# Indices of all fetched rows resident, staged slots placed by ScalarE, and transposing copies with neighbouring words innermost

**Profiler page.** The page is one execution under the profiler, slowest core; times in us unless marked ns, Lnnn a source line. Parts: engine busy times, 40 slices in busy tenths (PEclk is TensorE's granted clock), DMA queues, the critical chain, the costliest instruction groups (busy, mean ns, idle before and its releaser), DMA issues.

```text
span 436.0 us, 7181 instructions
## 1 busy us (share of the span) xinstructions
PE 359.6 (82%) x2661; PEld 336.7 (77%) x2661; DVE 292.4 (67%) x673; ACT 190.3 (44%) x360; POOL 303.3 (70%) x315
## 2 busy tenths in 40 slices
PE   0067579999799979799789989699799979789787
PEld 0056579889699968699689978699698969689676
DVE  3168869967966796387956886387966796256322
ACT  2025327358154635238144634228163725435081
POOL 6777637777777777777777777777777777777200
PEclk9997889999999999899999999899999999979899
DMA  4654526373164225522263225512163222212100
GB/s 108 120 175 158 153 67 185 108 112 83 51 100 105 56 55 93 110 53 61 56 117 85 62 55 83 117 49 67 53 113 94 57 55 68 55 50 54 36 2 1
DMA packets 24134, 35.72 MB, mean 82 GB/s; under 512 B 7858, under 2 KB 17690, under 8 KB 24100
## 3 DMA queue, kind: packets, MB, share of 16 engines
q0 software_dynamic: 9856, 20.20, 23.1%
q1 hardware_dynamic: 14244, 15.06, 11.9%
HBM read 35.24 MB, written 0.01 MB: 81 GB/s over the span
## 4 chain that ended last, share of the span: by engine, by line
POOL 32%; PE 24%; DMA 17%; issue 11%; DVE 7%; ACT 5%; SPq 3%; POOLq 0%; DVEq 0%; ACTq 0%
POOL rows L337 31%; DMA rows<-tbl,idx 9%; PE gram_ps L390 9%; DMA feat<-tbl 8%; PE pick_ps L413 7%; ACT gram L810 4%; DVE onehot L625 4%; PE mlp_ps L445 2%; PE turn_ps L375 2%; SPq L241 2%; PE mlp_ps L426 2%; DVE feat L658 1%; PE pick_ps L445 1%; POOL late_rows L337 1%; PE mlp_ps L428 1%
## 5 line engine op out<-in xcount | busy, mean ns | idle before, releaser
L337 POOL DMA_INDIRECT rows<-tbl,idx x304 | 298.7, 983 | 101.9 <-issue 87.8
L810 ACT ACTIVATE gram<-gram_ps 27x216 f32<-27x216 f32 x256 | 140.6, 549 | 111.1 <-PE gram_ps L390 108.4
L413 PE MATMUL pick_ps<-onehot,parts 125*128 125x256 f32 x864 | 121.6, 297 | 32.3 <-DVE onehot L625 17.9
L413 PEld LDWEIGHTS pick_ps<-onehot,parts 125*128 125x128 f32 x864 | 111.8, 202 | 37.3 <-issue 24.3
L625 DVE TENSOR_SCALAR onehot<-ids_b,row_id 125x256 fp32r<-125x256 int32 x432 | 131.8, 377 | 10.1 <-DMA ids_b<-ids_selected 10.1
L658 DVE COPY feat<-turn_ps 128x512 f32<-128x512 f32 (+1 forms) x90 | 75.5, 859 | 85.2 <-PE turn_ps L375 84.8
L390 PE MATMUL gram_ps<-feat 128*123 128x108 f32 x1024 | 122.1, 275 | 3.7 <-ACT gram L810 1.8
L390 PEld LDWEIGHTS gram_ps<-feat 128*123 128x123 f32 x1024 | 117.9, 191 | 7.0 <-ACT gram L810 2.5
L375 PE MATMUL turn_ps<-ident,rows 128*128 128x128 f32 x304 | 50.5, 283 | 36.2 <-DMA rows<-tbl,idx 29.1
L375 PEld LDWEIGHTS turn_ps<-ident,rows 128*128 128x128 f32 x304 | 37.2, 146 | 41.7 <-issue 21.4
L824 ACT ACTIVATE staged<-pick_ps 128x256 f32<-128x256 f32 x54 | 20.6, 382 | 58.1 <-PE pick_ps L413 57.5
(11 more groups left out here) (38 smaller groups left out, 116.4 us busy)
## 6 DMA issues: line engine op xcount, KB each, us to landing
ids_b<-ids_selected SPq DMA_DIRECT2D x8, 875.0 KB
rows<-tbl,idx POOLq DMA_INDIRECT x304, 3.0
feat<-tbl SPq DMA_DIRECT2D x7, 500.0 KB
staged<-dense_t SPq DMA_DIRECT2D x8, 128.0 KB, 2.4
zt<-dense_t SPq DMA_DIRECT2D x8, 128.0 KB, 2.3
w1z<-w_pairs SPq DMA_DIRECT2D x3, 234.0 KB
w1ab<-w_dense SPq DMA_DIRECT2D x2, 256.0 KB
w2s<-w SPq DMA_DIRECT2D x2, 256.0 KB, 2.8
```

The lines of the kernel that those rows point to most:

```text
L337: pool.indirect_dma_start(to, None, tables[table], bass.IndirectOffsetOnAxis(ap=idx[:, u, n:n + 1], axis=0))\
L413: m = pe.matmul(pick_ps, parts[:, o, q, c * D:(c + 1) * D], onehot[:, o % RING, c, :], start=(c == 0 and q == 0), stop=(c == CHUNKS - 1 an ...
L810: t = act.activation(gram[q, u, :, c * GB:(c + 1) * GB].rearrange("p g j -> p j g"), blocks[q, :, s * F:(s + 1) * F], ACT.Copy)
```

**Timings so far.**

| what | value |
|---|---|
| time, median of 3 runs | 437.93 us (435.21 to 438.33) |
| profiled execution, its own time | 437.81 us |
| span of the profile | 436.0 us |
| TensorE busy (matmuls) | 359.6 us, 82% |
| GpSimd busy | 303.3 us, 70% |
| VectorE busy | 292.4 us, 67% |
| ScalarE busy | 190.3 us, 44% |
| 304 fetches into `rows` | 298.7 us busy, 983 ns each |
| idle ahead of these fetches | 101.9 us, 87.8 us of it "issue" |
| one-hot, VectorE, x432 | 131.8 us, 377 ns each |
| turned copies, VectorE, 128x512 words, x60 | 62.6 us, 1044 ns each |
| gram copies, ScalarE, 27x216 words, x256 | 140.6 us, 549 ns each |
| copies of `staged`, VectorE, x16 | 16.5 us, 1033 ns each |

**Task.**

```python
combined = jnp.concatenate([dense_output[:, None, :], embeddings], axis=1)   # (2048, 27, 128)
interactions = jnp.einsum('bfd,bgd->bfg', combined, combined)
iu, ju = jnp.triu_indices(27, k=1)
z = jnp.concatenate([dense_output, interactions[:, iu, ju]], axis=1)
h = jnp.concatenate([z, r_dense_output], axis=1)                             # (2048, 607)
h = jnp.maximum(h @ W_top1 + b_top1, 0.0)                                    # 512 wide
h = jnp.maximum(h @ W_top2 + b_top2, 0.0)                                    # 256 wide
y = h @ W_top3
```

**Modification.** The indices of all sixteen tiles are held in one buffer, loaded by two DMAs at the start, so that neither GpSimd nor the queue of SyncE waits for an index load later. The copy of the staged slots into `feat` moves from VectorE to ScalarE, with other places in the order: the first of a pair behind the picks, the second behind the first gram copies. The copies into `gram` and `feat` (turned, late and staged) go over the same words, but the innermost loop now writes neighbouring words and reads with a stride; before it read neighbouring words and wrote with a stride of 32 words. Two semaphores that only counted passages go.

```diff
@@ -138,7 +138,7 @@
         b2s = sb("b2s", [P, H2], F32)
         parts = sb("parts", [CR, NS, PARTS, ROW], F32R)
-        idx = sb("idx", [P, 2, NF + NL], I32)
+        idx = sb("idx", [P, 2 * NP, NF + NL], I32)
         late_rows = sb("late_rows", [P, 2, NL, D], F32)
         rows = sb("rows", [P, 2, NF, D], F32)
         ids_b = sb("ids_b", [CR, 2, NS, N], I32)
...
@@ -181,8 +181,6 @@
         y_out = sem("y_out")
-        pool_passed = sem("pool_passed")
-        sp_passed = sem("sp_passed")
...
@@ -222,9 +220,8 @@
         @block.sync
         def _(sp):
-            def load_ids(i, u):
-                sp.dma_start(idx[:, u, :], ids_fetched[bass.ds(i * N + u * P, P), :])\
-                    .then_inc(ids_in[u], 16)
+            def load_ids(k, tiles):
+                sp.dma_start(idx[:, tiles, :], ids_fetched[:, tiles, :]).then_inc(ids_in[k], 16)
             def load_ids_b(i):
                 sp.dma_start(ids_b[:, i % 2, :, :], ids_selected[:, bass.ds(i * N, N)]
@@ -241,11 +238,11 @@
                 sp.dma_start(tables_s[o % STAGES], tables[SELECTED[o]].rearrange("(r c) d -> r (c d)", c=CHUNKS))\
                     .then_inc(table_in[o], 16)
-            load_ids(0, 0)
+            load_ids(0, slice(0, 1))
+            load_ids(1, slice(1, 2 * NP))
             load_table(0)
             load_ids_b(0)
             load_table(1)
-            load_ids(0, 1)
             for o in range(2, STAGES):
                 load_table(o)
             load_dense(0)
@@ -255,30 +252,17 @@
                 load_table(o)
             load_ids_b(1)
-            last_group = 16 * (GROUPS[-1][1] - GROUPS[-1][0])
-
-            def next_ids(i, u):
-
-                sp.wait_ge(rows_in[u][NG - 1], i * last_group + last_group)
-                sp.sem_inc(sp_passed, 1)
-                load_ids(i + 1, u)
-
             def next_dense(i):
                 sp.wait_ge(staged_taken, i * 2 + 2)
-                sp.sem_inc(sp_passed, 1)
                 load_dense(i + 1)
             def next_ids_b(i):
                 sp.wait_ge(onehot_done, (i + 1) * NS)
-                sp.sem_inc(sp_passed, 1)
                 load_ids_b(i + 2)
             def pair(i):
-                next_ids(i, 0)
                 next_dense(i)
-                next_ids(i, 1)
                 sp.wait_ge(hidden, i * C1)
-                sp.sem_inc(sp_passed, 1)
                 load_zt(i)
             def after_rows(i, u, g):
@@ -292,7 +276,6 @@
                 c = slice(half * C1 // 2, (half + 1) * C1 // 2)
                 sp.dma_start(w2s[:, c, :], w2.rearrange("(c k) n -> k c n", c=C1)[:, c, :]).then_inc(mlp_in, 16)
-            next_ids(0, 0)
             next_dense(0)
             after_rows(0, 1, 0)
             load_w1z(0)
@@ -300,7 +283,6 @@
             load_w1z(1)
             after_rows(0, 1, 2)
             load_w1z(2)
-            next_ids(0, 1)
             sp.dma_start(w1ab[:, 0, :], w1_dense[0]).then_inc(w1ab_in, 16)
             after_rows(1, 0, 0)
             sp.dma_start(w1ab[:, 1, :], w1_dense[1]).then_inc(w1ab_in, 16)
@@ -332,28 +314,25 @@
             pool.iota(row_i[:, :], pattern=[[1, CHUNKS]], base=0, channel_multiplier=CHUNKS)\
                 .then_inc(row_i_done, 1)
-            def fetch(to, u, n, table, landed):
+            def fetch(to, t, n, table, landed):
                 pool.indirect_dma_start(to, None, tables[table],
-                                        bass.IndirectOffsetOnAxis(ap=idx[:, u, n:n + 1], axis=0))\
+                                        bass.IndirectOffsetOnAxis(ap=idx[:, t, n:n + 1], axis=0))\
                     .then_inc(landed, 16)
             def fetch_tile(i, u, first=False, last=False):
-                pool.wait_ge(ids_in[u], i * 16 + 16)
-                if not first and not last:
-                    pool.sem_inc(pool_passed, 1)
+                t = i * 2 + u
+                pool.wait_ge(ids_in[min(t, 1)], 16)
                 if last:
                     for n in range(NL):
-                        fetch(late_rows[:, u, n, :], u, NF + n, LATE[n], late_in[u])
+                        fetch(late_rows[:, u, n, :], t, NF + n, LATE[n], late_in[u])
                 for g, (a, b) in enumerate(GROUPS):
                     if not first:
                         pool.wait_ge(turned, i * (2 * TURNS) + (u * TURNS + g + SKIPPED + 1))
-                        if not last:
-                            pool.sem_inc(pool_passed, 1)
                     for s in range(a, b):
-                        fetch(rows[:, u, s - S0, :], u, s - S0, FETCHED[s - S0], rows_in[u][g])
+                        fetch(rows[:, u, s - S0, :], t, s - S0, FETCHED[s - S0], rows_in[u][g])
             for u in range(2):
                 fetch_tile(0, u, first=True)
@@ -640,24 +619,16 @@
             def place_late(u):
                 dve.wait_ge(late_turned, u + 1)
-                dve.tensor_copy(feat[:, u, :, S0 - NL:S0].rearrange("d p s -> d s p"),
-                                pick_bank[:, 0:NL * P].rearrange("d (s p) -> d s p", p=P)).then_inc(late_taken, 1)
-
-            def place_staged(i, u, last=False):
-
-                slots = S0 - NL if last else S0
-                dve.wait_ge(pick_taken, i * NS + (slots))
-                dve.wait_ge(staged_in, i * 16 + 16)
-                dve.tensor_copy(feat[:, u, :, 0:slots].rearrange("d p s -> d s p"),
-                                staged[:, 0:slots, u * P:(u + 1) * P]).then_inc(staged_taken, 1)
+                dve.tensor_copy(feat[:, u, :, S0 - NL:S0],
+                                pick_bank[:, 0:NL * P].rearrange("d (s p) -> d p s", p=P)).then_inc(late_taken, 1)
             def place_rows(i, u, g, first=False):
                 a, b = GROUPS[g]
                 dve.wait_ge(turned, group_turn(i, u, g) + (rows_free + 1))
-                dve.tensor_copy(feat[:, u, :, a:b].rearrange("d p s -> d s p"),
+                dve.tensor_copy(feat[:, u, :, a:b],
                                 turn_ps[:, turn_bank(u, g, first), 0:(b - a) * P]
-                                .rearrange("d (s p) -> d s p", p=P)).then_inc(turn_taken, 1)
+                                .rearrange("d (s p) -> d p s", p=P)).then_inc(turn_taken, 1)
             def make_z(i, u):
@@ -696,7 +667,7 @@
                 make_onehot(0, o, first=True)
                 if o > 0:
                     make_low(o, tables_s[o % STAGES], leading[o % 2])
-            place_staged(0, 0)
+            dve.wait_ge(low_done, NS)
             dve.memset(feat[:, 1, :, F:SUB], 0.0).then_inc(feat_zero, 1)
             def score(i, u, ps=mlp_ps):
@@ -711,7 +682,6 @@
                 place_rows(i, 1, 0)
                 place_pairs(i - 1, 1)
-                place_staged(i, 1)
                 make_onehot(i + 1, 0)
                 place_rows(i, 1, 1)
                 make_z(i, 0)
@@ -738,12 +708,10 @@
                     place_late(0)
                 place_rows(i + 1, 0, 4)
                 place_rows(i + 1, 0, 5)
-                place_staged(i + 1, 0, last=before_last)
                 make_z(i, 1)
                 score(i - 1, 1)
             dve.sem_inc(second_taken, 1)
-            place_staged(0, 1)
             place_rows(0, 1, 0, first=True)
             make_onehot(1, 0)
             place_rows(0, 1, 1, first=True)
@@ -769,7 +737,6 @@
             place_rows(1, 0, 3)
             place_rows(1, 0, 4)
             place_rows(1, 0, 5)
-            place_staged(1, 0)
             make_z(0, 1)
             dve.wait_ge(mlp_in, 80)
             for i in range(1, NP - 2):
@@ -777,7 +744,6 @@
             pair(NP - 2, before_last=True)
             i = NP - 1
-            place_staged(i, 1, last=True)
             place_rows(i, 1, 0)
             place_pairs(i - 1, 1)
             place_late(1)
@@ -807,17 +773,26 @@
                 blocks = gram_ps[:, c % 2, :].rearrange("p (j x) -> p j x", j=GB)
                 for s in range(QUADS):
                     q = slice(s * SUB, s * SUB + F)
-                    t = act.activation(gram[q, u, :, c * GB:(c + 1) * GB].rearrange("p g j -> p j g"),
-                                       blocks[q, :, s * F:(s + 1) * F], ACT.Copy)
+                    t = act.activation(gram[q, u, :, c * GB:(c + 1) * GB],
+                                       blocks[q, :, s * F:(s + 1) * F].rearrange("p j g -> p g j"), ACT.Copy)
                 t.then_inc(gram_taken, 1)
             def place_first_rows(g):
                 a, b = GROUPS[g]
                 act.wait_ge(turned, group_turn(0, 0, g) + (rows_free + 1))
-                act.activation(feat[:, 0, :, a:b].rearrange("d p s -> d s p"),
+                act.activation(feat[:, 0, :, a:b],
                                turn_ps[:, turn_bank(0, g, True), 0:(b - a) * P]
-                               .rearrange("d (s p) -> d s p", p=P), ACT.Copy).then_inc(turn_taken, 1)
+                               .rearrange("d (s p) -> d p s", p=P), ACT.Copy).then_inc(turn_taken, 1)
+
+            def place_staged(i, u, last=False):
+
```

(17 more changed lines are left out.)

**Forecast.** GpSimd's 308 indirect fetches were taken to set the pace. 438 - 8.5 (stop) - 7.5 (long fetches) - 2 (copies behind the last fetch) + 3 (put back) = 423, about 2 less for TensorE: 421 us, range 412 to 431.

**Outcome.** The edit saved 4.4% of the run time.

The changed kernel takes 417.1 us (median of 4 runs, 416.33 to 419.11) against 436.7 us before on the same chip: a ratio of 0.9557, 95% interval 0.9503 to 0.9612. The spans of the profiles are 415.2 and 436.0 us. All of the 20.8 us between them can be placed by the last fetch: it starts at 389.09 us instead of 406.21 us (17.12 us earlier), and from there to the end it takes 26.16 us instead of 29.79 us (3.63 us less). Only 2.1 us of these 3.6 us come from the change: 1.5 us come from TensorE's clock, which in the profiled execution of the kernel before stood at 1.2 GHz (granted clock 0.50) from 407.2 to 410.6 us and behind the last fetch of the changed kernel never did (granted clock 1.00).

A forecast was written before the change was run, and what follows sets the result against it.

The forecast's parts named there:

- The stop for the indices: GpSimd after the first two tiles: resident indices end a standstill of 8.51 us, counted as 8.5 us off.
- The long fetches: GpSimd fetches beside VectorE's staged copies, two in each of seven later pairs, 0.4 to 0.8 us too long; 7.5 us off.
- The price of the staged copy on ScalarE: ScalarE, 44% busy, was to place the staged slots; only 1 us put back, for the start.
- The worth of the cheaper copies: Stores in short runs of words: about 2 us off behind the last fetch, about 2 us from holding TensorE less.
- relief for TensorE: Copies that hold TensorE less should return about 2 us, taking the sum from 423 to 421 us.
- The 3 us put back: Added to the time: 2 us because TensorE would bound some stretches, 1 us for the start.
- the 16 us expected: GpSimd's line of fetches: about what it gains, and what TensorE's row waits leave beside one wait of 13.1 us.
- The start: Bigger index load ahead of the tables, and ScalarE's first staged copies before the first gram: 1 us put back.
- The strongest way to the other side: Strided PSUM reads at 1.5 times the time hold TensorE over 3 us a pair; near 444 us; over 1% slower 0.04.

**Why the prediction was right in its time, and where it missed.**

**The main cause.** Two lines run side by side: the fetches on GpSimd, and the loop of TensorE, ScalarE and VectorE over the pairs. The time falls because the line of fetches got 17.12 us shorter and, at the same time, the loop fast enough to use that. The last fetch starts at 389.09 us instead of 406.21 us, and the stretch behind it takes 26.16 us instead of 29.79 us, 2.1 us of that by cheaper copies and 1.5 us by TensorE's clock, which in the profiled execution before stood at 1.2 GHz for 3.4 us there. That is the whole difference of the spans, 20.8 us. With the old loop order of gram and turned copies but all else of the change, the last fetch also starts at 389.88 us and the kernel takes 439.59 us, 0.6% more than before: the shorter line of fetches alone is worth nothing there.

**The stop for the indices.** The prediction took 8.5 us for it. Confirmed: with resident indices alone the kernel took 429.66 us against 438.03, 8.4 us less (5.6 to 11 by the interval), and the wait of 8.51 us was gone.

**The long fetches.** The prediction took 7.5 us in its sum for VectorE's staged copies, which made a fetch beside them longer, by its reading 0.4 to 0.8 us each. In the seven later pairs the fourteen long fetches have 0.2 to 0.75 us too much, 7.5 us in all. Confirmed: the busy time of all fetches fell from 302.5 to 293.8 us, and with the staged copies back on VectorE in their old order GpSimd was busy 301.9 us in place of 294.6 and the ratio to before was 0.9732 in place of 0.9557, 7.6 us. In the timeline of the kernel before, the fetch that starts at 192.26 us takes 1.70 us and ends at 193.96 us, just behind the staged copy (192.77 to 193.84 us). Another fetch, beside a copy of 2.3 ns a word, is not held:

```profile
195.51 0.95 POOL L337 DMA_INDIRECT rows<-tbl,idx  x1 [0.30 <-issue]
...
195.25 0.81 DVE L671 COPY pairs<-z 128x351 f32<-128x351 f32 x1
```

The same holds for all 17 fetches that meet a copy of `pairs` there, while each staged copy but the first, which meets no fetch, has one of 1.15 us or more beside it. The Trainium skill, SBUF — State Buffer, section "SBUF: two separate sides", describes this: the descriptors of a DMA issued from GpSimd can't be written while VectorE runs a copy of fp32 from SBUF to SBUF that takes both port pairs, and they follow when the copy ends. These rows agree. The Trainium skill, VectorE: DVE Perf Modes, section "What auto-detection actually checks", ties the quick form to even or equal outermost dimensions; the copy of `pairs`, which reads 27 by 13 words and writes 351 in a row, is the slow one, and the fetch beside it stays at 0.95 us, which agrees too.

**The price of the staged copy on ScalarE: the missed step.** The prediction counted ScalarE, 44% busy, as an engine with room and put back only 1 us at the start, for its staged copies and the bigger index load together. The copy costs 2.00 us there, not 1.06, and it stands between gram copies on which TensorE waits. Alone on the kernel before it brought the last fetch forward by 8.6 us and the time by only 0.4% (ratio 0.9958): the loop then took 48.0 us a pair, more than the 47.5 us of 38 fetches. With the old loop order and resident indices it took 45.7 us a pair with the staged copies on VectorE and 48.1 us with them on ScalarE, so the move costs the loop 2.4 us a pair; in the new loop order it is 43.6 against 44.8 us. A busy share did not tell this; the chain of waits with `gram`, staged copy, `gram` in a row did.

**The worth of the cheaper copies: right behind the last fetch, mis-sized for TensorE.** The prediction gave them about 2 us behind the last fetch and about 2 us of relief for TensorE. Behind the last fetch it was 2.1 us: from the first of the last grams to the end of their copies 8.7 us instead of 10.8. As for the rest, it depends on what else is done. Alone they brought 1.1% (433.21 us), since the fetches set the pace. In the changed kernel, taking them away costs 5.1 points of the ratio, some 22 us: the loop takes 48.1 us a pair with them gone and 44.8 us with them. The forecast came out near 417.1 us all the same, at 421, and in part by luck: the loop could make up for its late start and for the dear staged copies, but only because it became 3.3 us a pair quicker, and the forecast had seen neither side of that.

**The 3 us put back.** The prediction put back 2 us because TensorE would bound some stretches, and 1 us for the start. Neither was paid: GpSimd never stood still for over 0.31 us, and all 17.1 us of its shorter line reached the end. Less the 2 us of relief for TensorE, this made the forecast 1 us too long. The fetches gave 1.1 us more than the 16 us expected, and the clock behind the last fetch, in the profiled executions, 1.5 us that the prediction did not count.

**The start.** It is later than forecast, though it cost nothing at the end. TensorE's first grams start at 64.58 us instead of 60.84. This goes with the resident indices and not with the staged copies: in the four other kernels that were run with resident indices they start at 62.84 to 65.50 us, and in the three without at 59.93 to 61.65 us. The earliest of all is the kernel before with the staged copies alone on ScalarE, though two of them (3.87 us) stand before the grams there as well. How the index load delays them is open. Before the second pair the loop loses more: its first staged copy stands behind the last gram copies of the first pair in ScalarE's order, and TensorE waits 3.69 us for it. Then its clock is at 1.2 GHz from 102.0 to 108.8 us, and the first 32 grams take 6.49 us instead of 3.71 (TensorE, the changed kernel, then before):

```profile
102.88 6.49 PE L369 MATMUL gram_ps<-feat 128*123 128x108 f32 x32 [3.69 <-ACT feat L793]
...
94.16 3.71 PE L390 MATMUL gram_ps<-feat 128*123 128x108 f32 x32
```

Two pairs on, the loop is 8.0 us later than before (first grams at 150.59 us, before at 142.58), and it gains that back at 44.8 us a pair, against 47.5 us for a pair's 38 fetches. That is why the chain of waits now lies on TensorE for 63% of the span, and comes to the fetches again only at 376 us; GpSimd did not wait for the loop in between.

```profile
370.84 5.26 PE gram_ps L369 x48
376.10 0.45 PE turn_ps L354 x4
376.61 0.95 POOL rows L319
...
387.84 2.48 DMA rows<-tbl,idx
390.37 0.44 PE turn_ps L354 x2
```

**The strongest way to the other side** was that copies reading PSUM with a stride would run at 1.5 times their time. They ran at 0.6 to 0.7 of it: 342 ns for 549 and 688 ns for 1044.

**The parts don't add up.** Alone they bring 1.9% (indices), 1.1% (loop order) and 0.4% (staged), 3.4% in all; together 4.4%. That gap alone is within the noise of the four ratios. What is clear of it: indices and staged without the loop order lose 0.6%, where alone they gain 1.9 and 0.4%, and moving the staged copies on top of the other two brings 1.75 points (0.9732 to 0.9557), where alone it brings 0.4%. The two lines take turns in setting the end, so a part that shortens one is worth what the other allows. The pair of staged copies and loop order without the indices was not run.

**What to carry to other kernels.**

Where two lines run side by side, measure the free period of each (here 47.5 us for 38 fetches and 44.8 or 48.1 us for the loop) before adding up what a change takes off one of them. Before moving work to an engine with idle time, look what stands right ahead of and behind the new place in the chain, and price the instruction on the new engine in its new loop order. When a line of equal fetches on GpSimd has a few that are longer than the others, look at what VectorE copies at that moment. Before crediting a shorter stretch to a change, compare the granted clock in it.

**What the runs showed of the hardware.**

- The loop order of a copy is worth up to 44% of its time. Copies with a store every 128 bytes went from 1044 to 688 ns (VectorE, 512 words) and from 1054 to 590 ns (ScalarE, 512 words) when four neighbouring words are stored in a row; with two in a row 256 words went from 601 to 415 ns. With one slot only, where the stores remain 128 bytes apart in either order, nothing changed (379 and 382 ns for 128 words). The Trainium skill, SBUF — State Buffer, section "Door 1: The DMA port swizzle", states that SBUF works in lines of 16 bytes and that every access to a new line pays; the four forms agree with that.
- A read of SBUF with a stride costs in the same way: ScalarE's staged copy, reading every 1,024 bytes and storing eight neighbouring words, takes 2.00 us for 1024 words; its copy of 1024 words into `parts`, all neighbouring, takes 1.06 us.
- A read of PSUM with a stride of 512 bytes cost ScalarE nothing that shows: its one copy of 256 words to `feat` with that stride took 386 ns, and its copies of 256 words without a stride from PSUM to `staged` 384 ns. For VectorE there is no such pair; from 256 to 512 words its copy takes 273 ns more, 1.07 ns a word. The groups of the changed kernel by form:

```profile
L629 DVE COPY feat<-turn_ps 128x512 f32<-128x512 f32 x60 | 41.3, 688 | 91.1 <-PE turn_ps L354 90.8
...
L629 DVE COPY feat<-turn_ps 128x256 f32<-128x256 f32 x15 | 6.2, 415 | 2.5 <-PE turn_ps L354 2.5
L629 DVE COPY feat<-turn_ps 128x128 f32<-128x128 f32 x15 | 5.7, 382 | 9.0 <-PE turn_ps L354 9.0
...
L784 ACT ACTIVATE feat<-turn_ps 128x512 f32<-128x512 f32 x4 | 2.4, 590 | 0.0
```

- VectorE's copy of 1024 words from SBUF to SBUF stayed quick in either order (1.06 us with strided stores, 1.25 us with strided reads) and held the fetches in both. A fetch that had begun before the copy mostly ended 0.08 to 0.12 us behind it.
